# Two identity products behind each of the sixteen maxima products of the first image

**Profile.** The page is one execution under the profiler, slowest core; times in us unless marked ns, Lnnn a source line. Parts: engine busy times, 40 slices in busy tenths (PEclk is TensorE's granted clock), DMA queues, the critical chain, the costliest instruction groups (busy, mean ns, idle before and its releaser), DMA issues. The chain is left out here.

```text
span 1643.6 us, 24850 instructions
## 1 busy us (share of the span) xinstructions
PE 1506.9 (92%) x9011; PEld 734.8 (45%) x9011; DVE 1194.8 (73%) x1949; ACT 696.2 (42%) x838; POOL 484.0 (29%) x447
## 2 busy tenths in 40 slices
PE   4569999999999999999999999999999999899881
PEld 2234444445444444454444444544444444676551
DVE  4867788886877888867878888677566775477662
ACT  1124444444444444444444444445444444154440
POOL 4702222101003445010034450101600002557776
PEclk9759999999999999999999999999999999999996
DMA  8910000200000002000000000000000000244440
GB/s 339 407 39 1 1 1 1 53 1 1 27 2 11 11 11 74 1 1 11 17 8 8 7 15 1 1 4 27 24 1 1 1 1 17 91 133 132 131 120 1
DMA packets 36564, 71.16 MB, mean 43 GB/s; under 512 B 9545, under 2 KB 28390, under 8 KB 31580
## 3 DMA queue, kind: packets, MB, share of 16 engines
q1 hardware_dynamic: 27568, 59.83, 11.2%
q0 software_dynamic: 8640, 9.74, 1.9%
q10 hardware_dynamic: 236, 0.01, 0.0%
HBM read 27.81 MB, written 45.19 MB: 44 GB/s over the span
## 5 line engine op out<-in xcount | busy, mean ns | idle before, releaser
L1099 ACT ACTIVATE p<-ps_sa 128x1024 f32<-128x1024 f32 x512 | 524.4, 1024 | 655.3 <-PE ps_sa L898 652.7
L1370 DVE TENSOR_REDUCE mx<-ps_sa 128x2 f32<-128x1024 f32 x512 | 621.5, 1223 | 239.3 <-PE ps_sa L685 223.3
L815 PE MATMUL ps_o<-p,xn 128*64 128x512 f32 x2048 | 555.3, 621 | 0.2
L890 PE MATMUL ps_sa<-q,xT 64*128 64x512 f32 x1024 | 253.2, 491 | 8.7 <-ACT p L1099 6.6
L556 POOL DMA_INDIRECT slots_x<-xw,put_at x128 | 130.7, 1021 | 394.4 <-DVE put_at L1749 200.9
L685 PE MATMUL ps_sa<-xT,q 64*128 64x512 f32 x1024 | 215.6, 417 | 14.9 <-DVE mx L1370 12.1
L890 PEld LDWEIGHTS ps_sa<-q,xT 64*128 64x128 f32 x1024 | 96.0, 184 | 281.4 <-ACT p L1099 249.3
L898 PE MATMUL ps_sa<-q,xT 64*128 64x512 f32 x1024 | 206.5, 399 | 0.0
L892 PE MATMUL ps_sa<-q,xT 64*128 64x512 f32 x1024 | 203.8, 394 | 0.0
L815 PEld LDWEIGHTS ps_o<-p,xn 128*64 128x64 f32 x2048 | 101.8, 135 | 184.3 <-issue 177.0
L633 POOL DMA_INDIRECT out<-p,add_at x142 | 145.0, 1021 | 65.5 <-issue 41.2
(11 more groups left out here) (256 smaller groups left out, 1372.7 us busy)
## 6 DMA issues: line engine op xcount, KB each, us to landing
slots_x<-xw SPq DMA_DIRECT2D x26, 1040.0 KB, 22.9
h<-in_experts SPq DMA_DIRECT2D x72, 130.0 KB
xm<-slots_x SPq DMA_DIRECT2D x72, 130.0 KB
xh<-in_x SPq DMA_DIRECT2D x8, 528.0 KB, 7.3
xc<-in_x SPq DMA_DIRECT2D x8, 512.0 KB, 9.2
out<-h SPq DMA_DIRECT2D x4, 1024.0 KB, 3.9
out<-p,add_at POOLq DMA_INDIRECT x142
slots_x<-xw,put_at POOLq DMA_INDIRECT x128, 2.3
```

The lines of the kernel that those rows point to most:

```text
L815: mm = pe.matmul(ps_o[D * i:D * (i + 1), :], xn[:, t // G % 2, 2 * j + i, :], p32[:, j % R32, i * 512:(i + 1) * 512], start=(j == 0), stop ...
L890: pe.matmul(ps_s[:, 2 * (j % SB) + half, :], xT[rows, x, 0, keys], q1[rows, t % 3, :], start=True, stop=False)
L1099: act.activation(p32[:, j % R32, :], ps_s[:, 2 * (j % SB):2 * (j % SB) + 2, :], ACT.Exp, scale=SCALE).then_inc(p_ready, 1)
L1370: dve.tensor_reduce(mx[:, a % QT, 2 * (a // QT):2 * (a // QT) + 2], a_pair(base + p), AX.X, ALU.max).then_inc(a_used, 2)
```

**Timings so far.**

- time, median of 3: 1642.19 us (1641.87 to 1643.73)
- profiled execution, its own time: 1645.28 us
- its span: 1643.6 us
- mean granted TensorE clock: 0.967
- PE busy: 1506.9 us (92%)
- DVE busy: 1194.8 us (73%)
- ACT busy: 696.2 us (42%)

**Task.**

```python
def _L0_attn_ref(src, Wq, bq, Wk, bk, Wv, bv, Wo, bo):
    B, S, D = (4, 1024, 64)      # src here: (4, 4096, 64)
    q = src @ Wq.T + bq
    k = src @ Wk.T + bk
    v = src @ Wv.T + bv
    row_mask = (q[:, :, 0] != 0) & (k[:, :, 0] != 0)
    mask = row_mask[:, :, None]
    scores = jnp.einsum('bid,bjd->bij', q, k) * (1.0 / math.sqrt(D))
    scores = jnp.where(mask, scores, jnp.float32(-1000000000.0))
    prob = jax.nn.softmax(scores, axis=-1)
    prob = jnp.where(mask, prob, 0.0)
    out = jnp.einsum('bij,bjd->bid', prob, v)
    return out @ Wo.T + bo
...
h = _L0_tok_ref(x, ...)                          # 3x3 filter, weights per pixel
h = h + _L0_attn_ref(_layernorm(h, axis=-1), ...)
h = h + _L0_ffn_ref(_layernorm(h, axis=-1), ...) # 8 experts, one per token
```

**Modification.**

`keep_busy` moves ahead of `start`, unchanged, and `start` calls it with 2 behind each of the sixteen pairs of maxima products. Each call multiplies the 128x128 identity by itself in f32, twice, into the first 128 columns of `ps_s`; nothing reads the result, and no wait is added.

```diff
--- before.py
+++ after.py
@@ -757,6 +757,11 @@
                                    start=True, stop=True)
                 mm.then_inc(mrow_full, 1)
 
+            def keep_busy(n):
+
+                for _ in range(n):
+                    pe.matmul(ps_s[:, 0, 0:P], ident[:], ident[:], start=True, stop=True)
+
             def start():
 
                 pe.wait_ge(s_cset, 2)
@@ -797,12 +802,8 @@
                     if a == 3 * QT:
                         pe.wait_ge(xt_ready, 4)
                     a_products(0, ONE * TAP_ENTRIES + 2 * a, 0, a)
+                    keep_busy(2)
                 max_rows(0)
-
-            def keep_busy(n):
-
-                for _ in range(n):
-                    pe.matmul(ps_s[:, 0, 0:P], ident[:], ident[:], start=True, stop=True)
 
             def weigh(n):
```

**After the run.** New time over old: 1.0038, so close to no change.

The change makes the kernel slower: 1647.54 us (median; 1645.06 to 1652.94) against 1641.87 us on the same chips (1638.93 to 1645.74), a ratio of 1.0038, 95% interval 1.0028 to 1.0048. That is 5.7 us between the medians and about 6.2 us by the ratio. The forecast was 1640.7 us, with an upper end of 1645.

The account below looks back on a forecast made before the run. The prediction took VectorE to set the pace where the change acts, between 76 and 106 us. Loss 1 us, gains 1.5 and 1 us: 1 - 1.5 - 1 = -1.5 us, giving 1640.7 us, range 1637 to 1645.

Parts of the forecast that it names:

- VectorE sets the pace: Between 76 and 106 us VectorE reduces a pair in about 1.16 us; TensorE needs 0.80 us even at half clock.
- At full clock the identity products fit under VectorE's pace: In the sixteen pairs at full clock, 0.40 + 0.47 = 0.87 us with two identity products, under VectorE's 1.16.
- A pair at half clock takes 1.7 us: In the sixteen pairs at half clock, 0.80 + 0.9 = 1.7 us with identity products, 0.5 us over VectorE's 1.16.
- The clock rises after some 5 us of dense TensorE work: Within a run of maxima at half clock, dense TensorE work lifts the clock after some 5 us; it may fall again.
- Loss of six pairs, 3 us, of which 2 us disappear in waits: Perhaps six maxima pairs at half clock lose 0.5 us each; waits for layer-norm and split steps leave 1 us.
- Gains of 1.5 us in the waits and 1 us in the first attention steps: Waits containing a half-clock product shorten by 0.5 us each, about 1.5 us; attention from 107 to 120 us gains 1 us.
- The strongest way to the other side: Clock at half throughout, no wait hiding added work: 16 x 0.5 = 8 us, 1650 us; all slower outcomes 0.15.

**Why the prediction was wrong.**

**Main cause.** The identity products stand in TensorE's in-order stream between a pair of maxima products and the next, and TensorE is at half clock there. At 0.50 they lengthen the spacing of the pairs from VectorE's pace of about 1.16 us to 1.87 us. VectorE, which sets the time of this stretch, is left idle for 0.61 to 0.66 us before eight of its sixteen reductions, and for 0.25 and 0.29 us before two more. From the first pair to the row-maxima product (the product of `max_rows`) the stretch grows from 29.74 to 36.33 us: 6.6 us, against about 6.2 us (4.6 to 7.9) measured for the whole kernel. The rows of TensorE's timeline that bound the stretch and its two parts, in the kernel before:

```profile
76.47 1.22 PE L685 MATMUL ps_sa<-xT,q 64*128 64x512 f32 x4
...
83.45 1.65 PE L668 MATMUL ps_m<-xT,wq_p 128*128 128x256 f32 x6 [2.75 <-DVE xT L1300]
...
106.21 1.12 PE L756 MATMUL ps_m<-identr,rowmax 128*128 128x128 f32 x4 [1.68 <-DVE rowmax L1375]
```

and with the change (L668 is the second query product):

```profile
76.53 0.79 PE L685 MATMUL ps_sa<-xT,q 64*128 64x512 f32 x2
...
84.96 1.65 PE L668 MATMUL ps_m<-xT,wq_p 128*128 128x256 f32 x6 [0.87 <-DVE xT L1301]
...
112.86 1.11 PE L756 MATMUL ps_m<-identr,rowmax 128*128 128x128 f32 x4 [0.56 <-DVE rowmax L1376]
```

The differences of these starts are set beside those of two further kernels, in which 24 wide products (the identity times 512 columns, read by nobody) ran ahead of the first pair and had brought the clock to full; in us:

| kernel | first pair to second query product | from there to row-maxima product | sum |
|---|---|---|---|
| before | 6.98 | 22.76 | 29.74 |
| with the change | 8.43 | 27.90 | 36.33 |
| 24 wide products ahead, no identity | 6.68 (full clock) | 22.76 | 29.44 |
| 24 wide products ahead, with identity | 6.69 (full clock) | 27.91 | 34.60 |

The last two rows isolate the clock: behind the first four pairs the same identity products cost 0.01 us at full clock, and 1.45 us in the changed kernel at half (8.43 - 6.98). The clock fell back in the wait behind these four. Behind the other twelve, at half clock in all four kernels, the identity products cost 5.1 us with or without the wide products ahead.

Two more runs isolate the place. Of the sixteen pairs four are followed by a wait of TensorE, twelve directly by another pair. With only the eight identity products behind those four the kernel took 1640.48 us (0.9994 of before) and the stretch its old 29.74 us; with only the 24 behind the twelve it took 1647.09 us (1.0041) and the stretch 36.33 us.

The steps of the forecast, one by one:

- **VectorE sets the pace: right.** Its reductions keep their 1.22 us; they only start later.
- **At full clock the identity products fit under VectorE's pace: right, though undersized.** The forecast had 0.87 us for a pair with them; behind the 24 wide products it took 1.07 us, still below 1.16.
- **A pair at half clock takes 1.7 us: undersized.** It takes 1.87 us, 0.72 for the pair and 1.15 for the two identity products; the estimate for these had been 0.9 us, by doubling the average of a uniform block at full clock. With one identity product behind each pair instead of two, 0.72 us passes from its start to the next pair; the second adds 0.43 us (1.15 - 0.72), close to what the estimate had for each. So about 0.3 us (0.72 - 0.43) is paid for standing between maxima products, and the average out of a uniform block left this out. The number format is not the reason: two f32r products of 512 columns in the same place take 1.15 us too.
- **The clock rises after some 5 us of dense TensorE work: wrong, and the step that failed.** The forecast let only six pairs pay, because it expected the identity products to bring the clock up. TensorE was busy 12.89 of 13 us from 85 to 98 us and the granted clock stayed 0.50; it came to 1.00 only behind 126 us, in the attention steps. With two 512-column products in place of the two identity products the stretch was just as long, 36.33 us. The Trainium skill's page "TensorE: Matmul & The Clock Gate", under "What's actually happening", says that the default state is throttled and that activity releases it. The trace agrees in part: during 24 wide products in a row the granted clock rose from 0.50 to 1.00, and the maxima pairs right behind them took 0.50 us instead of 0.79. But a row of the profile that shows TensorE busy throughout is not evidence enough that the clock will rise.
- **Loss of six pairs, 3 us, of which 2 us disappear in waits: undersized.** With the clock at half throughout, VectorE waited for a maxima product at ten reductions where it had not before, 5.7 us by the timeline; a reduction that starts after a gap also loses the 0.08 us by which back-to-back ones overlap (two take 2.36 us, not 2 x 1.22), 0.8 us for ten. That is 6.5 of the 6.6 us. Only VectorE's other steps, such as the layer-norm sum between the second and the third reduction, hid any of it. The waits of TensorE absorbed only the eight identity products right in front of them: they end with VectorE's work, which itself comes later by what it lost before.
- **Gains of 1.5 us in the waits and 1 us in the first attention steps: the first did not come, the second is not shown.** VectorE's waits before the first, the eleventh and the thirteenth reduction are 2.10, 2.10 and 0.99 us in both kernels, since the products that end them still run at half clock. From the row-maxima product to the scores that follow the first product with the values it took 14.19 us in the profiled execution against 13.29 before. But this is one execution each, and with the 24 identity products between pairs alone, at the same pace of the pairs, it took 11.09 us; so these steps show neither a gain nor a loss by the change.
- **The strongest way to the other side came true in its main part.** The forecast named it: the clock at half throughout, nothing hidden by waits, 16 x 0.5 = 8 us. It gave all slower outcomes together 0.15, which was too little. The clock did stay at half, at a cost of 6.6 us. That this is near 8 us is partly luck: only twelve pairs pay, not sixteen, but each is 0.7 us over VectorE's pace (1.87 against 1.16), not 0.5, and VectorE's other steps hide a part.

What stays open: why the clock did not rise among the pairs with either kind of added work, and did rise in an unbroken block of wide products. Open too is the time of the kernel with the 24 wide products and no identity products: its row-maxima product starts 1.4 us later than before, and it took 1645.78 us, 1.0025 of before, or 4.1 us more; the interval of 0.8 to 7.4 us holds both.

**What to carry to other kernels.**

Filler work on an engine that runs in order is free only where the engine waits anyhow; between two products that another engine is waiting for, it must fit under that engine's pace at the clock that is granted there, not at the one it is meant to bring about. Price a filler by where it stands: two identity products took 1.15 us between the maxima products, against an estimate of 0.9 us from the average of a uniform block. And forecast a rise of the clock only from a stretch of the same mix of work that has shown it.

**What the runs showed of the hardware that was not expected.**

- TensorE busy for 12.89 of 13 us left the granted clock at 0.50, with f32 identity products between the pairs. With 512-column f32r products between them the lengths say the same (0.79 us for a pair). A block of 24 of the latter, 7.2 us long, ended at full clock, and the clock was at half again after four pairs with identity products and a wait of 2.3 us.
- The record of the clock can be wrong: one execution shows 1.00 for a stretch whose pairs all have their half-clock length (0.79 us, against 0.50 at full clock). The Trainium skill, on the page "TensorE: Matmul & The Clock Gate" under "Seeing it yourself", warns that trace events of the clock have been seen to be unreliable; this case agrees. Check the column against the length of a known product.
- The first attention steps took between 11.1 us (eight identity products, in the waits) and 14.2 us (the change) from the row-maxima product to the scores that follow the first product with the values, according to when the clock rose. Each is a single profiled execution, so how far this spreads the times of one kernel is not shown; between these kernels it is 3 us, and it is not counted in the 6.6 us.
